# Turning softmax probabilities with DMA transposes in six of sixteen attention tiles

### Which function is being tuned?

```python
def attention(hidden_q, kv_c, ...):
    q_big = einsum('bshk,hkq->bshq', hidden_q @ Wq.T, w_kc_q)
    kv_rope = kv_c * cos + rotate_half(kv_c) * sin
    scores = einsum('bhsr,bhlr->bhsl', q_big @ W_qr, kv_rope @ W_kr)
    attn = softmax(scores)                        # over L = 64
    ctx_c = einsum('bhsl,bld->bhsd', attn, kv_rope)
    return einsum('bhsd,hkd->bshk', ctx_c, w_kc_kv).reshape(b, s, H * K) @ Wo.T

def bit_linear(x, w, b):                          # x to 8-bit integers by row, w to -1, 0, 1
    scale_x = 127 / clip(max(abs(x)), 1e-5)
    gamma_w = clip(mean(abs(w)), 1e-5)
    return (clip(round(x * scale_x), -128, 127) / scale_x) @ (clip(round(w / gamma_w), -1, 1) * gamma_w).T + b

x = x + tanh(g_xattn) * attention(layernorm(x), ctx, ...)
x = x + tanh(g_ffn) * bit_linear(silu(bit_linear(n, gate)) * bit_linear(n, val), out)    # n = layernorm(x)
```

### What was edited?

In tiles 0, 1, 2, 3, 12 and 13 the probabilities are not turned on TensorE. ScalarE makes their high part in SBUF in one instruction, VectorE the low part in one more, both unturned, and the sync engine issues four DMA transposes of 128x512 fp16, two for each part, into the same turned buffer that `mix` reads. The unturned parts lie in the buffer of `unit_p` (tiles 0 to 2) or in parts of `GA` that are free (tiles 3, 12, 13). The transposes are issued at the end of the sync engine's step `t+1`, ahead of all the loads of step `t+2`, and the first loads into `unit_p` wait for the transposes that read it.

```diff
@@ -53,6 +53,7 @@
 MATS = (GATE, OUT, VAL)
+TURNED = (0, 1, 2, 3, 12, 13)
@@ -97,6 +98,7 @@
         probT = raf[:, 2048:4096].bitcast(F16).rearrange("p (s t j n) -> p s t j n", s=2, t=2, j=NJ)
+        parts = raf[:, 6144:8192].bitcast(F16).rearrange("p (s k n) -> p s k n", s=2, k=2)
         unit_s = raf[:, 4096:6144].rearrange("p (s n) -> p s n", s=2)
@@ -204,6 +206,7 @@
         l_t = [sem(f"l_t{i}") for i in range(2)]
+        l_p = [sem(f"l_p{i}") for i in range(2)]
@@ -229,6 +232,24 @@
             return not isinstance(t, int) or t < n
+        def turned(t):
+            return isinstance(t, int) and t in TURNED
+        def turned_count(t):
+            return len([k for k in TURNED if k <= t and k % 2 == t % 2])
+        def half_turns(t):
+            return 2 * t - 8 + 2 if not isinstance(t, int) else 2 * len([k for k in range(t + 1) if k not in TURNED])
+        def prob_part(t, k):
+            if t < TB - 1:
+                return parts[:, t % 2, k, :]
+            return GA[:, 1, k, 0, :] if t < TB else GA[:, 1, 2 * (t % 2) + k, 2, :]
@@ -288,6 +309,15 @@
+            def turn_parts(t, s):
+                sp.wait_ge(a_pTl, 2 * t + 2)
+                if old(t, 2):
+                    sp.wait_ge(a_pv, t - 1)
+                for k in range(2):
+                    for i in range(2):
+                        sp.dma_start_transpose(out=probT[:, s, k, 4 * i:4 * i + 4, :],
+                                               in_=prob_part(t, k)[:, 512 * i:512 * i + 512]).then_inc(l_p[s], 16)
             for b in range(B):
@@ -296,6 +326,8 @@
                                 sp.wait_ge(u_tern, 2 * t + i - 2 * TB - 1)
+                            elif t == TB:
+                                sp.wait_ge(l_p[i], 64 * turned_count(TB - 2 - i))
                             load_unit(unit_p, MATS[b - 1], i, s, q, l_up)
@@ -303,10 +335,16 @@
                             load_unit(unit_s, MATS[b], i, s, q, l_us)
+                    if isinstance(t, int) and turned(t - 1):
+                        turn_parts(t - 1, 1 - s)
                     tile(t, t % 2, t // 2, first=(t % TB == 0))
-                pairs(sp, TB * b + 2, TB * (b + 1), tile)
+                if b in (0, B - 1):
+                    tile(TB * b + 2, 0, TB * b // 2 + 1)
+                    tile(TB * b + 3, 1, TB * b // 2 + 1)
+                else:
+                    pairs(sp, TB * b + 2, TB * (b + 1), tile)
                 if b == 2:
@@ -316,7 +354,7 @@
                 turn_unit(MATS[-1], i, 1, TB // 2 - 1)
-            sp.wait_ge(a_pT, 2 * NT - 2)
+            sp.wait_ge(a_pT, half_turns(NT - 2))
             sp.dma_start(ob_sb, ob.rearrange("(a n) -> a n", a=1).to_broadcast((P, D))).then_inc(l_ob, 16)
@@ -543,8 +581,14 @@
+                if turned(t):
+                    act.wait_ge(a_prob, t + 1)
+                    if t == 2:
+                        act.wait_ge(l_p[s], 64)
+                    act.activation(prob_part(t, 0), prob[:, s, :], ACT.Copy).then_inc(a_pTh, 2)
+                    return
                 for i in range(2):
-                    act.wait_ge(a_pT, 2 * t + i + 1)
+                    act.wait_ge(a_pT, half_turns(t) + i - 1)
                     if old(t, 2) and i == 0:
@@ -838,7 +882,10 @@
                     pe.wait_ge(a_x1, t - 1)
-                pe.wait_ge(a_pTl, 2 * t + 2)
+                if turned(t):
+                    pe.wait_ge(l_p[s], 64 * turned_count(t))
+                else:
+                    pe.wait_ge(a_pTl, 2 * t + 2)
                 for j in range(NJ):
@@ -877,7 +924,7 @@
                     values(NJ - 1, 1)
-                else:
+                elif not turned(t - 1 if isinstance(t, int) else t):
                     turn_prob(t - 1, 1 - s)
@@ -1096,6 +1143,10 @@
             def prob_low(t, s):
+                if turned(t):
+                    dve.wait_ge(a_pTh, 2 * t + 2)
+                    dve.tensor_tensor(prob_part(t, 1), prob[:, s, :], prob_part(t, 0), ALU.subtract).then_inc(a_pTl, 2)
+                    return
                 for i in range(2):
@@ -1187,8 +1238,8 @@
                 dve.wait_ge(a_max, 2 * t + 2)
-                if old(t, 2):
-                    dve.wait_ge(a_pT, 2 * t - 2)
+                if old(t, 2) and not (isinstance(t, int) and turned(t - 2)):
+                    dve.wait_ge(a_pT, half_turns(t - 2))
                 dve.tensor_tensor(p, B01[:, :, :].rearrange("p q (h l) -> p (q h) l", l=L),
```

### What does the profiler show before the change?

How to read it: one execution, slowest core, us unless ns; L and a number is a source line. 1 busy time by engine, 2 the same in 40 slices (tenths; PEclk the granted TensorE clock), 3 DMA queues, 4 the chain that set the end, 5 groups by cost and what they waited for, 6 DMA issues and landing times.

```text
span 511.4 us, 7466 instructions
## 1 busy us (share of the span) xinstructions
PE 479.5 (94%) x2485; PEld 244.3 (48%) x2504; DVE 402.7 (79%) x732; ACT 261.1 (51%) x401; POOL 190.2 (37%) x207
## 2 busy tenths in 40 slices
PE   3998999999799999999999879999999999999976
PEld 2776784433455555555555434444444444444432
DVE  1268777656867999999999985999888888888771
ACT  2464997663554554444425211655656555555540
POOL 0000000000424777776688571324443334443300
PEclk9999999999999999999999979999999999999998
DMA  8997000056533789999955331033322333322323
GB/s 256 310 365 293 1 1 0 1 178 233 164 125 124 207 218 231 219 222 232 216 128 164 90 82 32 1 66 59 84 62 62 72 72 72 72 64 62 83 62 103
DMA packets 89375, 65.03 MB, mean 127 GB/s; under 512 B 64896, under 2 KB 71808, under 8 KB 88832
## 3 DMA queue, kind: packets, MB, share of 16 engines
q1 hardware_dynamic: 87712, 63.92, 46.5%
q10 hardware_dynamic: 1632, 0.72, 0.5%
HBM read 45.75 MB, written 4.19 MB: 98 GB/s over the span
## 4 chain that ended last, share of the span: by engine, by line
PE 78%; DVE 13%; issue 2%; POOL 2%; DMA 2%; ACT 2%; ACTq 0%; DVEq 0%; POOLq 0%
PE B L928 22%; PE B L844 13%; PE B L950 11%; PE B L819 11%; PE B L795 5%; PE B L766 5%; DVE RA L1111 3%; PE B L920 2%; DMA VA<-L_xattn_W_kr 2%; PE B L833 2%; PE B L751 1%; PE B L716 1%; POOL RA L378 1%; PE B L709 1%; DVE RA L1101 1%
## 5 line engine op out<-in xcount | busy, mean ns | idle before, releaser
L928 PE MATMUL B<-GA,RA 128*128 128x512 bf16 x500 | 114.7, 380 | 1.1 <-issue 0.6
L819 PE MATMUL B<-GA,RA 128*128 128x512 f16 x384 | 86.1, 379 | 2.7 <-DVE RA L1095 1.7
L844 PE MATMUL B<-VA,RA 128*128 128x512 f16 x384 | 87.4, 386 | 0.0
L378 POOL TENSOR_SCALAR RA<-RA,gam 128x1024 bf16<-128x1024 f32 x24 | 69.2, 2883 | 28.0 <-DVE RA L1111 20.0
L928 PEld LDWEIGHTS B<-GA,RA 128*128 128x128 bf16 x512 | 47.5, 98 | 59.9 <-issue 7.2
L950 PE MATMUL B<-VA 128*128 128x512 bf16 x249 | 61.5, 387 | 4.4 <-DVE XA L1301 4.0
L550 ACT ACTIVATE RA<-B 128x512 f16<-128x512 f32 x32 | 17.4, 594 | 94.3 <-PE B L833 94.3
L1265 DVE SCALAR_TENSOR_TENSOR VA<-B,unscale,GA 128x512 f32<-128x512 f32 x64 | 47.1, 748 | 20.1 <-PE B L928 15.8
L819 PEld LDWEIGHTS B<-GA,RA 128*128 128x128 f16 x384 | 37.3, 98 | 49.0 <-issue 3.4
L844 PEld LDWEIGHTS B<-VA,RA 128*128 128x128 f16 x384 | 38.0, 99 | 43.9 <-issue 3.2
L644 ACT ACTIVATE GA<-B,unscale 128x512 f32<-128x512 f32 x64 | 43.4, 686 | 20.4 <-PE B L928 19.7
(11 more groups left out here) (127 smaller groups left out, 705.4 us busy)
## 6 DMA issues: line engine op xcount, KB each, us to landing
RA<-L_ffn_gate_w SPq DMA_DIRECT2D x16, 512.0 KB, 4.3
RA<-L_ffn_out_w SPq DMA_DIRECT2D x16, 512.0 KB, 4.2
RA<-L_ffn_val_w SPq DMA_DIRECT2D x16, 512.0 KB, 3.9
VA<-L_xattn_Wq SPq DMA_DIRECT2D x4, 1024.0 KB, 11.2
XA<-L_xattn_Wo SPq DMA_DIRECT2D x4, 1024.0 KB, 15.2
XA<-x SPq DMA_DIRECT2D x4, 1024.0 KB, 9.0
out<-XA SPq DMA_DIRECT2D x16, 256.0 KB, 2.0
VA<-L_xattn_w_kc_q SPq DMA_DIRECT2D x1, 1536.0 KB, 13.1
```

The lines of the kernel that those rows point to most:

```text
L378: pool.tensor_scalar(below, unit_p[:, i, :], gam[:, 3, m:m + 1], None, ALU.is_lt).then_inc(u_below, 1)
L819: mm = pe.matmul(B01[:, half, :], xnT[:, s, xp, m, :], GA[:, gp, m, b, 512 * half:512 * half + 512], start=(n == 0), stop=(n == 3 * DM - 1))
L844: mm = pe.matmul(B45[s][:, :], probT[:, s, pp, j, :], VA[:, b, vp, j, :], start=(j == 0 and n == 0), stop=(j == NJ - 1 and n == 2))
L928: mm = pe.matmul(bank, xqT[:, s, m, :], w[:, c // 2, m, 512 * (c % 2):512 * (c % 2) + 512], start=(first and m == 0), stop=(not first and ...
```

### How fast was the old version?

| | before |
|---|---|
| device time, median of 3 runs (lowest to highest) | 510.56 us (508.07 to 511.67) |
| time of the profiled execution / its span | 513.26 us / 511.4 us |
| granted TensorE clock, mean of the span | 0.99 |
| TensorE busy | 479.5 us, 94% |
| VectorE busy | 402.7 us, 79% |
| ScalarE busy | 261.1 us, 51% |
| GpSimd busy | 190.2 us, 37% |
| 122 to 163 us (first attention tiles): TensorE, VectorE busy; DMA share | 36.66, 28.71 of 41.00 us; 0.46 |
| 163 to 251 us (middle): the same | 88.00, 84.04 of 88.00 us; 0.91 |
| 251 to 300 us (last tiles): the same | 44.68, 46.48 of 49.00 us; 0.55 |

### What was expected?

TensorE was taken as full through most attention tiles, VectorE nearly so and ending the late part. Sum: -3.1 (TensorE work removed) + 3.7 (tiles 4 and 5) + 2.6 (tiles 12 and 13) = +3.2 us, 510.6 to 513.8 us; range 508.5 to 518.

### Did it help?

Slower: a run takes 1.6% more time than it did.

The changed kernel takes 518.95 us (median of 4 runs, 518.16 to 519.61) against 511.12 us for the kernel before (4 runs, 508.07 to 511.85). The ratio is 1.0164, 95% interval 1.0119 to 1.0209: slower by 7.8 us. The profiled execution has a span of 517.8 us (before 511.4), the mean granted clock is 0.984 (before 0.990).

The account below looks back on a forecast made before the run.

Parts of the forecast that it names:

- What bounds the stretch, and the mechanism: Attention part: TensorE full, VectorE nearly, VectorE ends the late part; four transposes take 5.0 us of sync queue ahead of loads.
- The load: Weight load behind tile 12's transposes: leaves at 277.9 us where before it went out at 271.71, landing at 281.8.
- a loss of 2.6 us: Tiles 12 and 13: GpSimd's comparison ends at 284.7 where VectorE took up its weights at 282.11, 2.6 us lost.
- TensorE's gain: Attention tiles: removed transposes are 1.04 us a tile; at most tiles 1 to 3 count, 3.1 us gained.
- Tile 0: First attention tile: removing its TensorE transposes gains nothing, since VectorE holds TensorE up there anyway.
- the term for tiles 0 to 5: Early attention tiles: queued loads at tiles 4 and 5 lose an estimated 3.7 us, 0.6 more than the 3.1 gained.

### Why was the prediction wrong?

I forecast 513.8 us with a range to 518.0; it was 518.95. The direction was right, the size was not. The main cause of the 7.8 us: the four DMA transposes of a turned tile hold the sync engine 5.1 us, in front of the loads of feed-forward weights that GpSimd and VectorE must work off in the same tile, and TensorE waits for VectorE; behind such a gap its matmuls can run at the low clock on top. The queue's part is shown by two experiments on tiles 12 and 13. With TensorE's transposes all kept and only eight spare DMA transposes queued there, VectorE waited 2.69 us for GpSimd in tile 14, as it did (2.71 us) with those two tiles really turned, and the kernel took 512.45 us against 510.03. With the first load moved ahead of the transposes in the changed kernel, the loss from the scores of tile 13 to the end of the attention part fell from 2.54 to 0.69 us. For tiles 2 and 3, where the larger part of the loss arises, the same order of waits is read from the traces; with one load moved ahead there, its wait went and the next load had it. How much of it the queue alone would cost there is not shown.

Offsets below are counted from the scores of tile 1, against the kernel before.

**What bounds the stretch, and the mechanism.** Right. I had said that TensorE is full, VectorE nearly so, that the late part is ended by VectorE, and that loads behind the transposes would go out about 6 us late. The load was forecast for 277.9 us, in the kernel's own time before; with tiles 12 and 13 alone turned it went out at 275.75 on a run that was 2.15 us ahead from tile 1 on, so at 277.90 on that scale. Of its delay 5.12 us are issuing, and about 1.2 us the transposes' own wait at the head of the queue for the low part of tile 12. For tiles 12 and 13 I forecast a loss of 2.6 us. Turned alone they cost 2.08 us at the end of the attention part; in the changed kernel they cost 2.54 us there (3.30 us before a last stretch of 48 matmuls, which took 11.88 us in place of 12.64).

**TensorE's gain.** I took 1.04 us a tile from the busy time; the pipelined time that vanished was 0.87 us. For tiles 1 to 3 that is 2.6 us and not 3.1.

**Tile 0.** I said that it gives nothing since VectorE holds TensorE up there. It gives less than nothing. Its eight transposes had divided one wait of TensorE into two, 1.68 us ended by GpSimd and 1.74 us ended by VectorE; without them TensorE stood still 4.45 us, the granted clock then was 0.76 in the mean of the next 7.05 us, between its levels of 1.2 and 2.4 GHz, and the 24 matmuls took 7.04 us in place of 5.34. With eight idle TensorE transposes put back they took 5.35 us. This part has nothing to do with the queue: with tiles 0 and 1 alone turned the kernel had lost 0.75 us by tile 8. In the changed kernel the same 1.70 us followed the gap in tile 5.

**The step that failed** is the term for tiles 0 to 5: 3.7 us lost against 3.1 gained, 0.6 net. By the scores of tile 7 it was 4.75 us net. The 3.7 us were an estimate without a working, and they held no term for the clock. The waits came out near them; what was missing is two stretches at the low clock, 3.40 us. The smaller gain makes 0.5 us and 0.25 us is more waiting than estimated. The sign of the clock was in the trace of the kernel before: behind the gap of 4.32 us at the end of its attention part 48 matmuls took 12.64 us at a mean granted clock of 0.83, where 24 at the full clock take 5.34.

The account holds for this trace alone, as the parts don't add up freely. With the first low-clock stretch removed the kernel was 1.47 us further ahead at tile 4 and took the same time in the end (518.72 us): late loads held up the scores of tile 6, and these then ran at the low clock where the changed kernel's had not. What I had not followed through either is that three loads in a row come late there, not one, and close together: the DMA share was then 1.19 against 0.84 before, and two of them took 5.7 and 7.1 us from issue to use, where that matrix's loads land in a median of 4.3 us in the kernel before. Moving only the first of them forward gained nothing (5.32 us behind the kernel before at tile 8): GpSimd waited 5.45 us for the second. With tile 3 left on TensorE this chain does not arise: by tile 8 tiles 0, 1 and 2 cost 1.80 us, tile 3 alone 2.97 us more.

The Trainium skill, in "Perfetto Trace Analysis", section What "DMA-bound" means, lists the issuing engine's sequencer as a bound of its own beside the DMA engines. The trace agrees: four transposes fill 5.12 us of the sync engine's row while the DMA engines are busy 0.35 of the time. The Trainium skill says in "DMA: Bandwidth & Descriptors", section Issuing engines are not separate DMA queues, that the time to initiate a DMA is usually small relative to the DMA itself. For these transposes it is not: 1.27 us of issuing each, and they land 2.5 us after the issue begins. For the loads of weights the trace agrees: 0.37 to 0.58 us of issuing against 4.3 us to landing.

### What carries over to other kernels?

When work moves to DMA, count what the issuing engine pays for each instruction, and look at what stands behind it in program order: here 5.1 us of issuing in front of a load cost more than 0.87 us of TensorE's time gave. A queue in program order carries a delay to everything that its next entries feed, and moving one entry forward only moves the wait where the following ones are as urgent. Work on TensorE that fills a wait is not free to remove: two waits of 1.7 us cost no clock, one of 4.45 us cost 1.70 us more. A gap that a change opens on TensorE can cost its own length and a stretch at the low clock; if the kernel before has such a gap, the row behind it shows what one can cost.

### What did the runs show of the hardware that was not expected?

How long TensorE had stood still did not by itself tell whether the clock fell. Behind gaps of 2.61, 2.63 and 2.72 us before scores the 24 matmuls took 7.04 us, behind gaps of 1.79 and 2.80 us they took 5.35. Before the scores of tile 15, a gap of 3.19 us was followed by 7.04 us, one of 3.20 us by 5.35 us, and one of 3.41 us by 8.30 us. The last two rows are those of the kernel with TensorE kept busy in tile 0 and of the one with tiles 12 and 13 alone:

```profile
289.75 5.35 PE L863 MATMUL B<-GA,RA 128*128 128x512 f16 x24 [3.20 <-DVE RA L1147]
```

```profile
285.83 8.30 PE L863 MATMUL B<-GA,RA 128*128 128x512 f16 x24 [3.41 <-DVE RA L1142]
```

So a gap of a little over 3 us cost between nothing and 2.96 us (8.30 less 5.34) on top of itself in one and the same place, and offsets of these traces that differ by less than that can be such a difference.
